# Gathering the rows of a single-expert layer back as soon as the tiles that hold rows are stored

**Trace summary.** One profiled execution on the slowest core, in us unless ns is written; L12 is line 12 of the kernel. 1 busy time (PEld: TensorE's weight loads), 2 busy tenths in 40 slices (PEclk: granted clock), 3 DMA queues, 4 the chain that ended last, 5 costly groups with the idle time before them and its releaser, 6 DMA issues. The chain is left out here.

```text
span 1939.5 us, 32051 instructions
## 1 busy us (share of the span) xinstructions
PE 1587.9 (82%) x11558; PEld 1133.6 (58%) x11558; DVE 1015.8 (52%) x2006; ACT 744.1 (38%) x1778; POOL 487.9 (25%) x502
## 2 busy tenths in 40 slices
PE   0999999998486782999789999948876991799977
PEld 0455555555354461676689999935654771566654
DVE  3555565554556325666675554446763225455552
ACT  1245344444155131666443333326651220354440
POOL 0432333231010201201067635652102002432210
PEclk9999999999798695999799999969995996999985
DMA  3900000000050112000255422233316002000000
GB/s 125 311 22 9 9 7 2 1 1 1 23 181 10 47 49 64 18 25 10 78 169 166 140 89 65 62 100 99 104 42 214 28 22 73 25 17 17 10 11 19
DMA packets 70190, 119.58 MB, mean 62 GB/s; under 512 B 11284, under 2 KB 55892, under 8 KB 68568
## 3 DMA queue, kind: packets, MB, share of 16 engines
q1 hardware_dynamic: 57944, 90.10, 14.7%
q0 software_dynamic: 6048, 21.93, 3.5%
q10 hardware_dynamic: 6048, 5.51, 0.8%
HBM read 101.92 MB, written 30.54 MB: 68 GB/s over the span
## 5 line engine op out<-in xcount | busy, mean ns | idle before, releaser
L1040 DVE TENSOR_REDUCE a_nmax<-ps 112x2 f32<-112x750 f32 x192 | 171.2, 933 | 114.2 <-PE ps L874 71.8
L961 ACT ACTIVATE a_probs<-ps,a_nmax 112x375 f32<-112x375 f32 x384 | 188.8, 590 | 12.1 <-DVE a_nmax L1040 12.1
L891 PEld LDWEIGHTS ps<-ident,a_probs 112*125 112x125 f32 x1152 | 145.7, 191 | 65.9 <-issue 45.4
L891 PE MATMUL ps<-ident,a_probs 112*125 112x112 f32 x1152 | 173.3, 287 | 1.1 <-ACT a_probs L961 1.1
L223 PE MATMUL ps<-ident,xn 112*128 112x112 f32 x144 | 29.2, 398 | 162.1 <-DVE xn L183 150.6
L968 ACT ACTIVATE a_probsT<-ps 125x336 f32<-125x336 f32 x192 | 76.3, 448 | 138.3 <-PE ps L891 138.3
L223 PEld LDWEIGHTS ps<-ident,xn 112*128 112x128 f32 x144 | 26.1, 227 | 165.9 <-DVE xn L183 153.9
L1674 PE MATMUL ps<-e_up_high,e_x_high 128*128 (+2 forms) x336 | 111.8, 333 | 3.9 <-DVE e_h L1916 3.9
L874 PE MATMUL ps<-a_kT,a_qm 32*112 32x375 f32 x768 | 89.2, 534 | 28.4 <-ACT a_probs L961 23.6
L1675 PE MATMUL ps<-e_up_low,e_x_high 128*128 (+2 forms) x336 | 108.2, 322 | 0.0
L1676 PE MATMUL ps<-e_up_high,e_x_low 128*128 (+2 forms) x336 | 108.1, 322 | 0.0
(11 more groups left out here) (436 smaller groups left out, 3550.7 us busy)
## 6 DMA issues: line engine op xcount, KB each, us to landing
e_w<-in_L_ffn_W SPq DMA_DIRECT2D x16, 1024.0 KB, 9.4
e_w<-in_L_ffn_w SPq DMA_DIRECT2D x16, 512.0 KB, 8.1
e_x_tile<-sorted_x SPq DMA_DIRECT2D x32, 256.0 KB, 2.8
e_up_raw<-in_L_ffn_W POOLq DMA_DIRECT2D x5, 1364.0 KB, 6.5
a_cT<-in_ctxT SPq DMA_DIRECT2D x16, 375.0 KB, 3.0
sorted_x<-in_zeros SPq DMA_DIRECT2D x1, 5504.0 KB, 33.2
sorted_y<-in_zeros SPq DMA_DIRECT2D x1, 5504.0 KB, 49.4
e_up_raw<-in_L_ffn_W SPq DMA_DIRECT2D x4, 1364.0 KB, 6.7
```

The lines of the kernel that those rows point to most:

```text
L891: last = nc.tensor.transpose(ps[0:KT, TURN[at % 2], t * TQ:(t + 1) * TQ], probs[:, at % 8, t * KT:(t + 1) * KT], ident[0:TQ, 0:TQ])
L961: nc.scalar.activation(probs[:, (4 * i + j) % 8, :], ps[0:TQ, j, 0:CK], ACT.Exp, bias=nmax[:, i % 8, j:j + 1]).then_inc(exped, 1)
L1040: nc.vector.tensor_reduce(nmax[:, i % 8, 2 * pair:2 * pair + 2], ps[0:TQ, 2 * pair:2 * pair + 2, 0:CK], AX.X, ALU.max, negate=True).then_i ...
```

**Timings so far.**

| quantity | value |
|---|---|
| median of 3 runs | 1948.24 us (1941.53 to 1948.53) |
| the profiled execution's own time | 1941.35 us |
| its span in the profile | 1939.5 us |
| TensorE busy | 1587.9 us (82% of the span) |
| VectorE busy | 1015.8 us (52%) |
| ScalarE busy | 744.1 us (38%) |
| GpSimd busy | 487.9 us (25%) |
| granted TensorE clock at 700 to 723 us, the last tiles of e0 | 1.00 |
| the same at 723 to 738 us, the gathers of e0 | 0.59 |
| the same at 738 to 770 us | 0.50 |
| zero fill of one layer's sorted rows (1792 KB), issue to landing | 13.6 us |

**Reference program.**

```python
# layer 0 (F = 512): attention first, then
flat_e = g_idx * EXPERTS_PER_GROUP + e_idx_local        # one expert of 8 for each row
combine = jax.nn.one_hot(flat_e, E, dtype=xt.dtype) * (g_prob * e_prob)[:, None]
h = jax.nn.relu(jnp.einsum('td,edf->etf', xt, w1) + b1[:, None, :])
y = jnp.einsum('etf,efd->etd', h, w2) + b2[:, None, :]
out = jnp.einsum('te,etd->td', combine, y)
...
# layer 2 (D_FF = 1024)
top1 = jnp.argmax(probs, axis=-1)
gates = jax.nn.one_hot(top1, N_EXPERTS, dtype=x.dtype) * probs
h = jax.nn.relu(jnp.einsum('bsd,edf->besf', x, W1) + b1[:, None, :])
y = jnp.einsum('besf,efd->besd', h, W2) + b2[:, None, :]
out = jnp.einsum('bse,besd->bsd', gates, y)
```

**Change tried.** The gathered rows no longer use the memory of `up`: e0 has a buffer `yg` of its own, e2 takes the buffer of the input rows, which the scatter has read by then. VectorE copies the first tile after each expert's last one to integers (`until_id`); its last entry is the number of tiles that hold rows. The sync engine waits, after it has issued the store of tile i, for the store of tile i - 1 and counts it in `done`. GpSimd waits until `done` has reached the number of tiles that hold rows, does a one-element multiply (`idle`), and gathers. The tiles behind run as before, and VectorE's adds still stand behind its last tile copy. The first attention phase now also zeroes the two `sorted_y` of these layers, 1792 KB each.

```diff
-        up = sb("up", [P, 2, max(F, 4 * D)])
+        up = sb("up", [P, 2, F])
...
-        yg = up[0:TQ, :, :].rearrange("p a (b d) -> p (a b) d", d=D)
+        yg = sb("yg", [TQ, B, D]) if hier else rows
+        until_id, idle = sb("until_id", [1, E], I32), sb("idle", [1, 2])
...
                 sp.wait_ge(out_copied, i + 1)
                 sp.dma_start(ys[i * P:(i + 1) * P, :], o_tile[:, i % 4, :]).then_inc(stored[i % 4], 16)
+                if i:
+                    sp.wait_ge(stored[(i - 1) % 4], 16 * ((i - 1) // 4 + 1))
+                    sp.sem_inc(done, 1)
+            sp.wait_ge(stored[(NT - 1) % 4], 16 * ((NT - 1) // 4 + 1))
+            sp.sem_inc(done, 1)
...
             pool.wait_ge(scattered, 16 * B * (turn_no + 1))
-            for j in range(4):
-                pool.wait_ge(stored[j], 16 * len(range(j, NT, 4)))
-            pool.wait_ge(hT_ready, H_BANKS * NT)
+            pool.wait_ge(pads_ready, 5)
+            pool.wait_ge(done, pool.value_load(until_id[0:1, E - 1:E], min_val=N // P, max_val=NT))
+            nc.gpsimd.tensor_tensor(idle[:, 1:2], idle[:, 0:1], idle[:, 0:1], ALU.mult).then_inc(waited, 1)
             for b in range(B):
                 nc.gpsimd.indirect_dma_start(yg[:, b, :], None, ys[:, :], bass.IndirectOffsetOnAxis(slot_id[:, b:b + 1], 0))\
                     .then_inc(gathered[b], 16)
...
             chain.step(v.tensor_tensor(until[:], first[:], used[:], ALU.add))
+            chain.step(v.tensor_copy(until_id[:], until[0:1, :]))
...
-                xnT, first_normal, y, [(t, A["zeros"]) for t in sorted_x[:2]] + [(t[2], A["zeros4"]) for t in (sorted_x, sorted_y)])
+                xnT, first_normal, y, [(t, A["zeros"]) for t in sorted_x[:2] + sorted_y[:2]] + [(t[2], A["zeros4"]) for t in (sorted_x, sorted_y)])
```

More of the change, by code:

```diff
@@ L1992, in sparse_experts @@
         out_ready, out_copied, b1_ready = sem("out_ready"), sem("out_copied"), sem("b1_ready")
-        added = sem("added")
+        added, done, waited = sem("added"), sem("done"), sem("waited")
         weight_sem, weight_count = weights_landed
         block = core["phases"].block(c)
-        H_BANKS = UB
         @block.sync
@@ L2020, in _ @@
                 nc.gpsimd.memset(t[:, 0:4, :], 0.0).then_inc(pads_ready, 1)
+            nc.gpsimd.memset(idle[:, 0:1], 0.0).then_inc(pads_ready, 1)
             pool.wait_ge(slots_ready, 1)
@@ L2185, in _ @@
                 chain.step(v.scalar_tensor_tensor(one_hot, one_hot, 0.5, is_top, ALU.is_lt, ALU.mult))
-                dve.wait_ge(pads_ready, 4)
+                dve.wait_ge(pads_ready, 5)
                 v.tensor_tensor(sel.rearrange("p b (g e) -> p b g e", e=2), epick[:], bcast(one_hot, 3, 2), ALU.mult).then_inc(sel_ready, 1)
             else:
-                dve.wait_ge(pads_ready, 4)
+                dve.wait_ge(pads_ready, 5)
                 v.scalar_tensor_tensor(sel, one_hot, 0.5, is_top, ALU.is_lt, ALU.mult).then_inc(sel_ready, 1)
```

**Forecast.** The prediction took the unoverlapped chain behind the tiles of e0 and e2, 14.48 and 14.43 us, to lie on the path; 1948.2 - 21 + 1 gave 1928 us, range 1920 to 1938.

**Effect.** Faster: a run takes 0.74% less time than it did.

The changed kernel takes 1932.64 us (median of 4 runs, 1930.73 to 1932.96) against 1948.12 us before (4 runs, 1941.53 to 1948.53). The ratio is 0.9926 with a 95% interval of 0.9904 to 0.9948: 15.5 us less, and by the interval between 10.1 and 18.7 us less (1948.12 x 0.0052 and x 0.0096). The time lies within the range that was forecast, but 4.6 us above the forecast figure.

A forecast was written before the change was run, and what follows sets the result against it.

The forecast's parts named there:

- e0: Layer's end: with at most 10 filled tiles gathers start some 8.5 us before last copy's end; 3.8 us left, 10.6 removed.
- what stood behind the tiles: End of each single-expert layer: unoverlapped chain from last tile copy to last add, 14.48 us in e0, 14.43 us in e2.
- the count of tiles with rows: Tiles holding rows in e0 and e2: likely 10 or 11 of 14, from 896 rows over 8 experts.
- the count of stored tiles: Signal that releases the gathers: moves about one tile late, so e0 needs 10 tiles or fewer, e2 11 or fewer.
- the way to a slower kernel: Both layers fill 13 or 14 tiles, nothing starts earlier, added fill and copy cost time: 1951 us; slower: 0.02.
- e2's term: End of e2: gathers start before the tiles end, which removes 10.6 us.
- the two terms: Ends of e0 and e2: the earlier gathers remove 10.6 us in each, 21 us in all.
- the costs: Routing path and first attention phase: small copy well under 1 us, zero fill delays no wait; 1 us in the sum.
- the clock: Idle stretch behind the tiles: clock already at 0.5 there and should still fall, so it gives little back.

**Why the prediction was right in its range and wrong about one layer.**

The forecast was 1928 us, with a range from 1920 to 1938; 1932.64 us were measured. Below, e0 is the single-expert layer 0 and e2 the single-expert layer 2.

**The main cause.** The change gains because the chain of last store, wait, eight gathers and last add no longer stands wholly behind the tile loop. With every part of the change kept but GpSimd waiting for all 14 stores, the kernel took 1948.28 us, against 1948.04 before, and 1932.64 us with the early start. In e0 the stretch from the end of the last tile copy to the end of the last add fell from 14.48 to 3.55 us, in e2 from 14.43 to 12.68 us.

**Right: what stood behind the tiles.** The prediction put 14.5 us at the end of each layer on the path, overlapped by nothing. With the gathers held in both layers the traces give 14.49 and 14.40 us back. A gather's row on GpSimd lasts 0.93 us, while its data lands 2.8 us after issue. Perfetto Trace Analysis of the Trainium skill (section DMA Instruction — SWDGE (GPSIMD)) says that such a row ends once the descriptors are written, not once the data has moved, and the trace agrees: the last add of e0 starts at 724.50 us, 1.87 us behind the end of its gather's row (721.70 + 0.93 = 722.63).

**Right: e0.** The forecast was a start some 8.5 us ahead of the last copy's end if at most 10 tiles hold rows, 3.8 us left and 10.6 us gained. It was 10 tiles, 8.4 us, 3.55 us and 10.9 us. With the early start in e0 alone the kernel took 1935.47 us, 12.6 us less than before (by the interval between 6.8 and 17.1 us less). That the count was 10 is luck as far as the prediction goes: it had no row for it.

**Wrong: e2.** The step that failed is the count of tiles with rows. It was taken as 10 or 11 of 14 in both layers, from 896 rows spread over 8 experts, and no row of the profile bore on it. e2 fills 13: its gathers are released 0.49 us after the last copy ends, and the gain there is 1.75 us and not 10.6. With two more empty tiles in each layer, e2's first gather stood 8.0 us ahead of the last copy's end and 3.85 us were left, so the mechanism as forecast holds there once there are tiles to hide under. That the count of stored tiles comes one tile late was forecast and holds; without it e2 would have started its gathers about 3.0 us earlier, by an estimate from the traces. Of the way to a slower kernel that the prediction named, both layers with 13 or 14 full tiles, one layer came true.

**The sum.** With e2's term at 1.75 us the two terms make 12.7 us and the forecast would have been 1935.4 us, before the 1 us allowed for costs. The measured gain is 15.5 us with an interval from 10.1 to 18.7, which holds 12.7. The other 2.8 us have no cause shown; without them, and with the 1 us for costs, the time would have been 1936.4 us. The range, which reached 10 us above the forecast, covered an error of 8.9 us in e2's term, and that the total came within 4.6 us of 1928 is in part luck.

**Right: the costs.** The added zero fill, the buffer, the small copy and the counting were put at 1 us. The kernel with the gathers held carries all of them and has a ratio of 1.0008 (0.9987 to 1.0029) to the kernel before. The zero fill itself was mis-sized: 13.6 us from issue to landing were forecast for each of its two transfers of 1792 KB, and 22.5 us were measured, without a visible effect on the total. The end of the phase with the zero fill, by the start of the next layer norm, is at 509.8 to 513.0 us in the three traces of the kernel before and at 509.8 to 515.5 us in the five of kernels that carry it; single traces can't tell a cost of some microseconds there.

**Right, in part: the clock.** It was forecast that the clock would still fall in the idle stretch and give little back. It did fall: 0.93 over 721 to 725 us in the changed kernel and 0.50 from there. The prediction said nothing of where it rises again in later phases. In the last attention, which no edit touches, the rise, counted from TensorE's restart, came about 20 us later in the traces of changed code, and the stretch took 259 to 261 us against 252. That hid half of the gain when one trace was laid beside the other. With the gathers held the stretch was long too (259.1 us), and yet the median was that of the kernel before, so the timed medians show no loss of that size. The cause of the later rise stays open.

**What to carry to other kernels.**

When work of a size known only at run time is padded to the worst case, an early release is worth what the padding hides: count the padded units of the real data, for each instance, before summing the gain. Here the same edit brought 10.9 us with four empty tiles and 1.75 us with one. Where the padding is short, look at the delay of the release signal too: a count that comes one tile late took about 3.0 us (an estimate) from the layer with one empty tile. Lay single traces side by side stage by stage, and take the total from repeated runs: a stage that the edit doesn't touch moved by 7.7 us.

**What the runs showed of the hardware that was not expected.**

The granted clock came back at different points after TensorE's same restart. In the last attention of the kernel before, first matmul at 1653.6 us, it was at full speed some 5 us later. In the changed kernel, first matmul at 1636.9 us, it stayed at 0.50 (1.2 GHz) for over 20 us, although TensorE was busy for 3.6 to 4.3 us of each 5 us in between. Each row below is a window: from:to in us, length, busy us of TensorE (PE), its weight loads (PEld), VectorE, ScalarE and GpSimd, each with its number of instructions, then the granted clock, the DMA share and GB/s. Kernel before:

```profile
1655.00:1660.00 5.00, 3.82 (x15) 2.73 (x14) 0.00 (x0) 1.09 (x4) 1.47 (x3) 0.74 0.38 144
1660.00:1665.00 5.00, 3.08 (x9) 1.36 (x8) 0.61 (x1) 1.03 (x2) 4.06 (x5) 1.00 0.00 0
```

Changed kernel:

```profile
1639.00:1644.00 5.00, 3.82 (x12) 2.55 (x11) 0.00 (x0) 1.09 (x4) 2.15 (x4) 0.50 0.27 105
1644.00:1649.00 5.00, 3.58 (x7) 1.20 (x5) 0.61 (x1) 0.57 (x1) 2.45 (x4) 0.50 0.00 0
1649.00:1654.00 5.00, 4.33 (x7) 2.07 (x8) 0.00 (x0) 1.86 (x2) 1.77 (x2) 0.50 0.00 0
1654.00:1659.00 5.00, 4.24 (x15) 1.92 (x17) 1.03 (x2) 0.00 (x0) 1.22 (x2) 0.50 0.00 0
1659.00:1664.00 5.00, 3.90 (x33) 2.04 (x25) 2.48 (x3) 1.96 (x4) 4.92 (x8) 0.93 0.00 0
```

TensorE: Matmul & The Clock Gate of the Trainium skill (section Part 1: The HAM clock gate) says that the window by which the clock is released runs free of the kernel, and that the point of release therefore varies by 500 ns either way. The traces don't agree with that size: the point was the same within about 1 us in the three traces of the kernel before and again in the two of the changed kernel, and between the kernels it differs by about 20 us. The traced runs of the kernel before were all short ones, so whether the point goes with the kernel or with the run isn't shown.

The kernel before, unchanged, ran between 1936.8 and 1953.5 us over its runs, a spread larger than the whole gain.
